# Gate tables of the experts filled from a tile of eight rows in SBUF instead of from memory

### What does this kernel compute?

```python
gate = jnp.einsum('bsd,ed->bse', x, Wg) + routing_bias
_, top_idx = jax.lax.top_k(gate, K)                       # K = 4 of E = 8
mask = jax.nn.one_hot(top_idx, E, dtype=gate.dtype).sum(-2)
probs = jax.nn.softmax(jnp.where(mask > 0, gate, -jnp.inf), axis=-1)
weights = probs * mask
out = _swiglu(x, Ws1, Ws2, Ws3)
h1 = jnp.einsum('bsd,ehd->ebsh', x, W1)
h2 = jnp.einsum('bsd,ehd->ebsh', x, W2)
eo = jnp.einsum('ebsh,edh->ebsd', jax.nn.sigmoid(h1) * h1 * h2, W3)
out = out + jnp.einsum('ebsd,bse->bsd', eo, weights)
```

### Which lines change?

The store to `gate_scratch` and its wait go. Every table is copied straight from `wT` in SBUF, its rows repeated by a step of zero in the source. ScalarE, before it writes the next unit's gates into `wT`, now waits for the first gating of the packed chunks (which comes after the first nine tables landed) and for the tenth table, instead of for the store.

```diff
             def gate_weights(u):
                 sp.wait_ge(wT_sb, u + 1)
-                rows = slice(u * EXPERTS, (u + 1) * EXPERTS)
-                sp.dma_start(gate_scratch[rows, :], wT).then_inc(w_out, 16)
-                sp.wait_ge(w_out, (u + 1) * 16)
                 for n in range(EXPERTS + 2):
...
                     if n < EXPERTS:
-                        sp.dma_start(wb[n], gate_scratch[u * EXPERTS + n:u * EXPERTS + n + 1, :].partition_broadcast(ROWS)
-                                     ).then_inc(wb_in[n], 16)
+                        sp.dma_start(wb[n], wT[n:n + 1, None, :].to_broadcast([1, ROWS, UTOK])).then_inc(wb_in[n], 16)
                     else:
                         k = PACK if n == WB_PACKED else ENDS
                         sp.dma_start(wb[n][0:EXPERTS * k, :],
-                                     gate_scratch[rows, None, :].to_broadcast([EXPERTS, k, UTOK])).then_inc(wb_in[n], 16)
+                                     wT[:, None, :].to_broadcast([EXPERTS, k, UTOK])).then_inc(wb_in[n], 16)
...
+        P_TABLES = FULL * (1 + EXPERTS)
...
                 act_e.wait_ge(wT_ps, n + 1)
                 if not isinstance(n, int):
-                    act_e.wait_ge(w_out, n * 16)
+
+                    act_e.wait_ge(silu_gated, n * GATED + (P_TABLES - FIRST_GATED + 1 - GATED))
+                    act_e.wait_ge(wb_in[WB_LAST], n * 16)
```

More of the change, by code:

```diff
@@ L224, in flamingo_kernel @@
         gate_sub, gate_exped, w1_done = sem("gate_sub"), sem("gate_exp"), sem("w1_done")
-        wT_ps, wT_sb, w_out = sem("wT_ps"), sem("wT_sb"), sem("w_out")
+        wT_ps, wT_sb = sem("wT_ps"), sem("wT_sb")
         wb_in = [sem(f"wb_in{i}") for i in range(EXPERTS + 2)]
```

### What did one profiled run look like?

How to read it: one execution, slowest core, us unless ns; L and a number is a source line. 1 busy time by engine, 2 the same in 40 slices (tenths; PEclk the granted TensorE clock), 3 DMA queues, 4 the chain that set the end, 5 groups by cost and what they waited for, 6 DMA issues and landing times.

```text
span 348.7 us, 5437 instructions
## 1 busy us (share of the span) xinstructions
PE 324.0 (93%) x1700; PEld 262.5 (75%) x1700; DVE 244.4 (70%) x633; ACT 208.1 (60%) x373; POOL 214.2 (61%) x186
## 2 busy tenths in 40 slices
PE   5988799999799989999999999999999999999994
PEld 4677677866678887787777888777888777888882
DVE  3689587676889884765877666777665778656663
ACT  2488456672677974775555576555575555655651
POOL 3389659876798852755554665554555544666560
PEclk9999899999999999999999999999999999999999
DMA  7400154200000004300007000008100007100000
GB/s 234 171 1 3 68 204 137 69 2 0 0 2 1 2 1 146 138 0 0 1 26 258 30 0 0 0 3 270 39 0 0 0 2 259 53 0 2 2 0 30
DMA packets 8791, 18.76 MB, mean 54 GB/s; under 512 B 1123, under 2 KB 1348, under 8 KB 8772
## 3 DMA queue, kind: packets, MB, share of 16 engines
q1 hardware_dynamic: 8516, 18.16, 15.3%
q10 hardware_dynamic: 256, 0.36, 0.3%
HBM read 17.40 MB, written 1.11 MB: 53 GB/s over the span
## 4 chain that ended last, share of the span: by engine, by line
PE 47%; DVE 18%; issue 17%; POOL 12%; ACT 3%; DMA 1%; POOLq 1%; DVEq 0%; SPq 0%; ACTq 0%
PE bank L1026 8%; PE bank L1028 8%; PE bank L1027 8%; POOL arena L443 8%; PE bank L1310 4%; PE bank L1312 3%; PE bank L1311 3%; PE bank L1108 3%; DVE ssum L813 2%; POOL arena L394 2%; DVE bank L900 2%; DVE stats L704 2%; DVE smax L805 2%; PE bank L1092 1%; DVE act_lo L929 1%
## 5 line engine op out<-in xcount | busy, mean ns | idle before, releaser
L900 DVE TENSOR_TENSOR bank<-arena,bank 128x512 f32<-128x512 f32 x96 | 66.6, 694 | 63.9 <-POOL arena L443 60.3
L576 ACT ACTIVATE arena<-bank 128x512 f32<-128x512 f32 x96 | 57.5, 598 | 59.5 <-PE bank L1028 59.1
L443 POOL TENSOR_TENSOR arena<-arena 128x512 f32<-128x512 f32 (+1 forms) x48 | 62.2, 1296 | 46.2 <-ACT arena L576 46.2
L1026 PE MATMUL bank<-xt_hi,ewh 128*128 (+1 forms) x192 | 76.3, 397 | 0.0
L1028 PE MATMUL bank<-xt_hi,ewl 128*128 (+1 forms) x192 | 75.4, 393 | 0.0
L1027 PE MATMUL bank<-xt_lo,ewh 128*128 (+1 forms) x192 | 74.9, 390 | 0.0
L637 ACT ACTIVATE act_hi<-bank 128x512 fp32r<-128x512 f32 x96 | 57.4, 598 | 20.5 <-DVE bank L900 17.3
L1005 DVE TENSOR_TENSOR act_lo<-bank,act_hi 128x512 fp32r<-128x512 f32 x96 | 65.5, 682 | 0.4
L1310 PE MATMUL bank<-act_hi,ewh 128*128 128x512 f32 x96 | 39.5, 411 | 3.9 <-DVE act_lo L1005 3.8
L1028 PEld LDWEIGHTS bank<-xt_hi,ewl 128*128 128x128 f32 x192 | 36.1, 188 | 8.1
L1027 PEld LDWEIGHTS bank<-xt_lo,ewh 128*128 128x128 f32 x192 | 36.1, 188 | 7.7
(11 more groups left out here) (167 smaller groups left out, 568.6 us busy)
## 6 DMA issues: line engine op xcount, KB each, us to landing
arena<-gate_scratch SPq DMA_DIRECT2D x16, 256.0 KB, 6.2
ew_raw<-ew_dram SPq DMA_DIRECT2D x4, 576.0 KB, 4.4
arena<-ew_dram SPq DMA_DIRECT2D x4, 576.0 KB, 4.2
g_hi<-gate_scratch SPq DMA_DIRECT2D x8, 256.0 KB, 3.5
g_lo<-gate_scratch SPq DMA_DIRECT2D x8, 256.0 KB, 4.4
vw<-gate_scratch SPq DMA_DIRECT2D x4, 256.0 KB, 5.5
out_dram<-X SPq DMA_DIRECT2D x4, 256.0 KB, 2.1
X<-x_dram SPq DMA_DIRECT2D x3, 256.0 KB, 5.5
```

The source lines that it names most:

```text
L443: nc.gpsimd.tensor_tensor(silu[0:rows, r, :], silu[0:rows, r, :], wb[n][0:rows, :], ALU.mult).then_inc(silu_gated, 1)
L576: nc.scalar.activation(silu[:, j % 3, :], hbank(j)[:], ACT.Silu).then_inc(silu_done, 1)
L900: nc.vector.tensor_tensor(vbank(j)[:], silu[:, j % 3, :], vbank(j)[:], ALU.mult).then_inc(act_done, 1)
L1026: nc.tensor.matmul(out_, h, mh, start=True, stop=False)
```

### How long did it take before?

| what | before |
|---|---|
| median of three runs | 352.13 us (351.85 to 353.72) |
| the profiled execution's own time | 351.13 us |
| its span | 348.7 us |
| TensorE busy | 324.0 us, 93% |
| VectorE busy | 244.4 us, 70% |
| GpSimd busy | 214.2 us, 61% |
| ScalarE busy | 208.1 us, 60% |
| DMA, mean over the span | 54 GB/s, 18.76 MB |

### What was predicted before the run?

The prediction took slow table reads off one SBUF partition to bound the kernel: three longer unit intervals add 125 us, the last unit about 40, 352 + 165, about 515 us. It predicted 510 us, range 349.8 to 535.

### Faster or slower?

The kernel now needs 45.6% more time.

The changed kernel takes 511.25 us (median of four runs, 509.89 to 513.05), against 351.99 us before (median of four): a ratio of 1.4565, 95% interval 1.4493 to 1.4638. The profiled execution took 509.98 us, its span is 507.7 us, 159.0 more than before. The matmuls and VectorE's operations are the same in number and order.

What follows compares the result with a forecast made beforehand.

Steps and rivals of the forecast that it cites:

- reads off one partition share a slow path: In the first eight table loads: 128 reads of one SBUF partition share one path at about one engine's rate, 26 GB/s.
- the price of a table: In SyncE's queue: 256 KB at 26 GB/s takes 10 us a table, against 4.1 us for two chunks to consume it.
- From the first issue to the eighth table: In each unit's table loads: the eight tables would take 82 us.
- The packed table, from eight partitions: After the eight tables of a unit: the packed table would take about 5 us more.
- From there to the copy of the next gates: After the packed table: some three chunks, 6 us, until ScalarE's copy into the gate rows.
- The spacing of units: Between units: gate rows come 93 us apart instead of 47 to 53; three such intervals add 125 us.
- the stretch from the last unit's first DMA to the end: Last unit: packed table lands 87 us after its issue, then six chunks and the close; about 40 us more.
- Why units don't overlap: At unit changes: ScalarE may overwrite gate rows only after a unit's tables landed, so units come 93 us apart.
- The saving: At GpSimd's first table wait: removing the store and its wait saves up to 1.48 us once, giving 350.7 us.
- its other figure, 505 us at 9.5 us a table: For the whole kernel: at the skill's 27.6 GB/s for partitions 0 to 3, 9.5 us a table and 505 us.

### Why was the prediction right, and where its steps were off?

The main cause of the 159 us more: each of the first eight tables of a unit is 256 KB read off one SBUF partition, 128 times over, and reads off one partition and its neighbours come at about 27 GB/s in all. A table then takes 9.6 us, and its two chunks use it up in 4.1. In the changed kernel 16 busy DMA engines moved 27 GB/s; with the source four neighbouring partitions, 0 to 3, it was 25 GB/s and 546.72 us; with partitions 0, 4, 8 and 12, as many repeats and bytes, it was 101 GB/s and 350.13 us. So it is which partitions are read, not the repeating nor the copy within SBUF. The Trainium skill, "SBUF — State Buffer", section "Door 1: The DMA port swizzle", puts partitions 0 to 3 on one port and gives 27.6 GB/s for transfers on them; the traces agree, with 25 GB/s off these four and about 27 off one partition at a time.

The forecast's range, 349.8 to 535 us, reached from no change to far slower, so that the time lies in it says little. What held is that reads off one partition share a slow path, and the price of a table. Point by point:

- *The price of a table.* The forecast took a sixteenth of the queue's best slice before, 26 GB/s and 10 us a table, while saying that no row showed many reads off one partition. It held: most loads held SyncE 9.59 us. From the first issue to the eighth table it forecast 82 us; measured, 209.38 - 132.07 = 77.3 us, 4.7 less, and 77.3 us in the three other units too. That such reads share a path of about one engine's rate was a guess that no row before gave; the 27 GB/s came with all 16 engines busy, so the limit is in what is read and not in one engine.
- *The packed table, from eight partitions.* Forecast about 5 us more; it came 214.47 - 209.38 = 5.1 us later, and 5.6 us later in the other units.
- *From there to the copy of the next gates.* Forecast three chunks at 2.06 us, 6 us; the copy began at 223.12, 8.65 us later. Most of this miss is a reading of the kernel before: its chunks are not 2.06 us apart here. There the first packed chunk was gated at 171.03 and the copy began at 178.99, 7.96 us later, at a granted clock of 1.00 (GpSimd's rows, then ScalarE's copy):

```profile
171.03 1.30 POOL L443 TENSOR_TENSOR arena<-arena 128x512 f32<-128x512 f32 x1 [0.76 <-ACT arena L576]
...
178.69 1.30 POOL L443 TENSOR_TENSOR arena<-arena 128x512 f32<-128x512 f32 x1 [1.99 <-ACT arena L576]
...
178.99 0.57 ACT L495 ACTIVATE vw<-bank 8x512 f32<-8x512 f32 x1
```

  In the changed kernel TensorE also ran at a lower clock in this stretch, which the forecast had not in it; against the 7.96 us that leaves, as an estimate, 0.7 us to the clock. In the next two units the stretch took 8.40 and 7.38 us. A window of the changed kernel within it (busy us of each engine, then the granted clock):

```profile
core 0: us, PE busy (x) PEld busy (x) DVE busy (x) ACT busy (x) POOL busy (x), PEclk, DMA share, GB/s
...
216.00:222.00 6.00, 6.00 (x24) 4.64 (x24) 4.07 (x12) 2.18 (x4) 2.55 (x2) 0.76 0.00 0
```

- *The spacing of units.* Forecast 93 us, measured 91.64, 91.85 and 90.87: the tables were forecast too long and the way to the copy too short. Three intervals add 274.4 - 153.8 = 120.6 us (forecast 125), the stretch from the last unit's first DMA to the end went from 348.7 - 286.2 = 62.5 to 507.7 - 406.4 = 101.3 us, 38.8 more (forecast 40). With the first group 0.3 us earlier that is the 159.0 us by which the span grew. The last unit's store in the kernel before, from SyncE's queue:

```profile
286.20 0.29 SPq L326 DMA_DIRECT2D gate_scratch<-vw  x1
```

- *Why units don't overlap.* This step failed as it was put: "ScalarE may overwrite the gate rows only after a unit's tables landed, so no unit overlaps the next". That permission bound nothing. The new waits alone, with tables from memory, made no difference (350.50 us, ratio 0.9996), and in the changed kernel ScalarE comes to the copy without a pause, when the DMA queue has been empty since about 215 us. ScalarE's timeline there; the idle time before would stand in brackets:

```profile
222.64 0.59 ACT L637 ACTIVATE act_hi<-bank 128x512 fp32r<-128x512 f32 x1
223.12 0.57 ACT L495 ACTIVATE vw<-bank 8x512 f32<-8x512 f32 x1
```

  What stands between the units is the order of instructions. The copy is at the step of chunk 21, behind ScalarE's work on the chunks before; that waits for TensorE, whose down products wait for gated chunks and so for tables. The chain of the first unit change (start, us, what) goes from the last expert's gating, right after the eighth table, to its down product, through TensorE without a pause until 222.12 us, over chunk 21's silu, and to the copy:

```profile
209.38 1.27 POOL arena L441
...
213.37 0.80 PE bank L1310
...
223.23 0.47 ACT vw L495
```

  So the packed table, a term of the forecast's sum, lies beside this chain; it is the same at the second unit change, and at the third the chain goes over the packed table. That an earlier place for the copy would let units overlap was not tried.
- *The saving.* Forecast up to 1.48 us, once, if the tables came as fast as from memory. With tables copied from 128 partitions the first unit was 1.64 us shorter and the others not, and the whole took 348.78 us, ratio 0.9881 (0.9806 to 0.9956). The 1.48 us would be 0.996, just above the interval; with such tables GpSimd also no longer stands for the first load. In the change as it was made, the saving is gone: the first table came 12.0 us after its issue, against 5.0 us after the store's issue before.

The way to the copy was forecast 1.4 to 2.7 us too short and the tables 4.7 us too long. Besides, the forecast's terms add up to 352 + 165 = 517 us, where it put about 515 and then 510 without a term for the difference; its other figure, 505 us at 9.5 us a table, doesn't come out of the sum either, which with 0.7 us less for each of 32 tables gives about 493 us, an estimate. So that 510 lies so near to 511.25 is in part luck.

### What carries over to other kernels?

Before a tile in memory is replaced by one in SBUF as the source of a repeated row, ask how many separate groups of partitions the reads come from, and set the time of one load against the time that its readers take to use it up. Here it was 9.6 us against 4.1, where loads of the same size from memory or from four spread partitions were hidden behind the chunks. The kernel with four spread partitions leaves out the gates; whether the gates themselves, laid out over spread partitions, would make the change pay was not run. A round trip over memory that shows once in the chain, 1.5 us here, is small change against a slow transfer that is paid eight times in each of four units.

### What did the runs show of the hardware that was not expected?

- Loads of rows in memory, each repeated over many partitions, come at 410 GB/s in the best slice; reads of one row in SBUF, repeated 128 times, at about 27. Memory is the better source for a repeated row here.
- Copies whose source has four partitions in its first dimension kept some two tenths of the engines' time busy, and moved 101 GB/s with sources apart; the copy repeated off one partition, with 128 repeats as its first long dimension, kept nine tenths busy. The Trainium skill, "DMA: Bandwidth & Descriptors", section "Why a DMA increments its semaphore by 16 and not by 1", says that the slowest dimension longer than one, of source and destination, sets how many engines take part. By it these copies ran on an estimated four of the 16 engines, and the busy share agrees: 0.23 from 140 to 180 us with partitions 0 to 3.
- A backlog stops the engine that issues: after the first two tables each load held SyncE for 6.2 to 9.6 us, where the same issue took about 0.6 us with copies from 128 partitions. A table landed 32.3 us after its issue in the median, over three tables behind. The output's store, on the same queue, took 10.2 us to land where it had taken 2.1.
- TensorE stood for want of gated chunks, busy 256 of the 376 us from 132 to 508 us. Its granted clock was 0.83 to 0.87 over the four units against 1.00 before, and its busy time rose from 324.0 to 371.0 us for the same instructions.
